# Edge stage of a two-layer graph network: transposes moved from TensorE to DMA, and a rearranged preparation

**Profiler page.** The page is one execution under the profiler, slowest core; times in us unless marked ns, Lnnn a source line. Parts: engine busy times, 40 slices in busy tenths (PEclk is TensorE's granted clock), DMA queues, the critical chain, the costliest instruction groups (busy, mean ns, idle before and its releaser), DMA issues. The chain is left out here.

```text
span 3192.7 us, 58172 instructions
## 1 busy us (share of the span) xinstructions
PE 2940.0 (92%) x15785; PEld 1797.2 (56%) x15785; DVE 2564.1 (80%) x8771; ACT 1856.4 (58%) x4210; POOL 1781.3 (56%) x1691
## 2 busy tenths in 40 slices
PE   6888999799999977999999999999999999996774
PEld 4555666466666644555555555555555555553442
DVE  7999898755555566888888888888888888877996
ACT  3444554355555534666666666666666666655886
POOL 2777577577777735444445444544444454413776
PEclk9999999899999988999999999999999999998998
DMA  5888997556556545555555555555555555536985
GB/s 168 275 273 271 330 320 245 156 191 202 202 192 210 195 158 167 188 192 179 181 196 185 181 186 197 179 185 189 192 179 181 197 184 182 186 109 204 278 276 164
DMA packets 343600, 648.29 MB, mean 203 GB/s; under 512 B 43230, under 2 KB 250762, under 8 KB 343462
## 3 DMA queue, kind: packets, MB, share of 16 engines
q1 hardware_dynamic: 261174, 411.39, 38.5%
q0 software_dynamic: 75744, 232.45, 22.9%
q10 hardware_dynamic: 6544, 2.89, 0.4%
HBM read 338.64 MB, written 322.05 MB: 207 GB/s over the span
## 5 line engine op out<-in xcount | busy, mean ns | idle before, releaser
L1197 POOL TENSOR_TENSOR u_hc<-u_hc 128x1536 f32<-128x1536 f32 x98 | 270.3, 2758 | 650.0 <-DVE u_h L1360 541.0
L1000 PE MATMUL bank<-w_node,xT 128*128 128x384 f32 x1564 | 568.1, 492 | 26.0 <-ACT bank L617 25.8
L1562 PE MATMUL bank<-xh,w1h 128*128 128x512 f16 x1568 | 468.8, 381 | 10.8 <-DVE xl L1387 5.3
L1562 PE MATMUL bank<-xl,w1h 128*128 128x512 f16 x1568 | 467.3, 380 | 0.0
L1562 PE MATMUL bank<-xh,w1l 128*128 128x512 f16 x1568 | 467.3, 380 | 0.0
L1274 ACT ACTIVATE hidT<-bank,b1c 128x512 f32<-128x512 f32 x392 | 269.2, 687 | 335.9 <-PE bank L1562 297.4
L1381 DVE TENSOR_SCALAR hidT<-bank,b1c 128x512 f32<-128x512 f32 x392 | 294.3, 751 | 184.6 <-PE bank L1562 184.3
L617 ACT ACTIVATE bank<-bias_all 128x512 f32<-128x512 f32 x391 | 234.2, 599 | 339.0 <-DVE H L710 338.5
L1000 PEld LDWEIGHTS bank<-w_node,xT 128*128 128x128 f32 x1564 | 281.2, 192 | 177.0 <-ACT bank L617 29.7
L1328 ACT ACTIVATE o_row<-h_row,row_nb,row_r 128x256 f32<-128x256 f32 x390 | 222.2, 593 | 256.2 <-DMA h_row<-hc_tab 256.2
L1577 PE MATMUL bank<-hidT,w2f 128*64 128x256 f32 x3136 | 360.1, 381 | 7.8 <-issue 1.8
(11 more groups left out here) (298 smaller groups left out, 5996.3 us busy)
## 6 DMA issues: line engine op xcount, KB each, us to landing
hc_tab<-H SPq DMA_DIRECT2D x78, 960.0 KB
er<-edge_tab SPq DMA_DIRECT2D x98, 512.0 KB
X<-in_x SPq DMA_DIRECT2D x78, 640.0 KB, 4.8
h_row<-hc_tab SPq DMA_DIRECT2D x97, 512.0 KB, 7.7
out_x<-o_row SPq DMA_DIRECT2D x97, 512.0 KB, 2.7
hc_tab<-zero_row SPq DMA_DIRECT2D x10, 4032.0 KB, 18.1
hc_tab<-zero_row SPq DMA_DIRECT2D x9, 3840.0 KB, 17.9
edge_tab<-u_x SPq DMA_DIRECT2D x98, 256.0 KB, 4.2
```

What stands on the lines that cost most here:

```text
L1000: ins = t_.matmul(p[:, 0:384], xT[t // 2 % XR][:, t % 2, c * P:(c + 1) * P], w_node[:, c, :], start=False, stop=c == 1, skip_group_check=True)
L1197: g.tensor_tensor(c, c, u_hc[s][:, :, MULT:MULT + 3].unsqueeze(3).to_broadcast([P, 4, 3, P]), ALU.mult).then_inc(u_scaled, 1)
L1562: ins = t_.matmul(bank[2 + m % 2][:, :], w[:, c, m * P:(m + 1) * P], xx[s][:, c, :], start=n == 0, stop=n == 5)
```

**Starting point.**

| | before |
|---|---|
| median time | 3195.02 us |
| profiled execution's own time | 3194.64 us |
| its span in the trace | 3192.7 us |
| TensorE (PE) busy | 2940.0 us (92%) |
| VectorE (DVE) busy | 2564.1 us (80%) |
| ScalarE (ACT) busy | 1856.4 us (58%) |
| GpSimd (POOL) busy | 1781.3 us (56%) |
| mean granted TensorE clock | 0.977 of full speed |

**Reference program.**

```python
x = layernorm(x + layer0(x, ...))      # mean of neighbours, W_mean, W_ego, W_nb, gate

def head(w1, bb1, w2, bb2, a1, aab1, a2, aab2):          # for each of 4 heads
    feats = maximum(x @ w1 + bb1, 0.0) @ w2 + bb2        # 256 -> 256 -> 64
    x_cat = concatenate([feats[row], feats[col], elem[:, None]], axis=1)
    hid = maximum(x_cat @ a1 + aab1, 0.0)
    e1 = leaky_relu((hid @ a2 + aab2)[:, 0], 0.2)
    w = exp(e1 - max(e1))
    pooled = segment_sum(w[:, None] * feats[col], row)
    return pooled / (segment_sum(w, row) + 1e-10)[:, None]

x = layernorm(x + concat(heads))
```

**Modification.** In the edge stage ScalarE writes the high part eh (scaled, float16) straight from the normalized rows u_x, edge by edge, and VectorE the low part el. SyncE then issues two DMA transposes a unit that turn them into xh and xl, and TensorE's `turn` is gone; the two banks it used become two more for `hidden`. `low` and `high` move in their engines' rounds, and SyncE's round is reordered, with the load of H rows first. In the preparation VectorE waits for src alone, makes the constants itself, and builds the one-hot planes by 16 compares of all digits with one constant; GpSimd copies the records; the loads of x and the first matmuls of the node stage's banks are issued here; ScalarE's wait for its weights moves to the end of the node stage. The last stage reuses semaphores for its loads.

Preparation, the core:

```diff
-                for to, vec in ((tmp_i[:, 0, :], src), (tmp_i[:, 1, :], dst), (ew[:, :], edge_weight)):
-                    sp.dma_start(to[:, 0:EC], vec[0:P * EC].rearrange("(p t) -> p t", p=P)).then_inc(key_sem, 16)
+                sp.dma_start(tmp_i[:, 0, 0:EC], src[0:P * EC].rearrange("(p t) -> p t", p=P)).then_inc(key_sem, 16)
+                sp.wait_ge(const_ready, 1)
+                sp.dma_start(tmp_i[0:ER, 0, EC:ET], src[P * EC:E].unsqueeze(1)).then_inc(key_sem, 16)
+                for to, vec in ((tmp_i[:, 1, :], dst), (ew[:, :], edge_weight)):
+                    sp.dma_start(to[:, 0:EC], vec[0:P * EC].rearrange("(p t) -> p t", p=P)).then_inc(ends_sem, 16)
+                    sp.dma_start(to[0:ER, EC:ET], vec[P * EC:E].unsqueeze(1)).then_inc(ends_sem, 16)
...
+                for h in range(XB):
+                    sp.dma_start(X[h][:, :, :], x_main[:, h * HALF:(h + 1) * HALF, :]).then_inc(x_in[h], 16)
...
+                pool.wait_ge(ends_sem, 64)
+                hop.done(g.tensor_copy(rec[:, :, 0], tmp_i[:, 0, :]))
+                hop.done(g.tensor_copy(rec[:, :, 1], tmp_i[:, 1, :]))
+                hop.done(g.tensor_copy(rec[:, :, 2], ew[:, :]))
...
-                dve.wait_ge(key_sem, 96)
...
+                st.done(v.tensor_tensor_scan(count_up[:, :], one_row[:, :], one_row[:, :], 0.0, ALU.mult, ALU.add))
...
+                st.done(v.tensor_scalar(ident[:, :], column[:, 0:P], iota_p[:, :], None, ALU.is_equal))
+                st.done(v.tensor_scalar(below[:, :], column[:, 0:P], iota_p[:, :], None, ALU.is_gt))
+                dve.wait_ge(key_sem, 32)
...
-                    v.tensor_tensor(oh4[:, n, :, :], nib[:, n, :].unsqueeze(2).to_broadcast([P, ET, 16]),
-                                    iota_d[:, 0:16].unsqueeze(1).to_broadcast([P, ET, 16]), ALU.is_equal)\
-                        .then_inc(planes_ready, 1)
...
+                for k in range(16):
+                    v.tensor_scalar(oh4[:, :, k, :], nib[:, :, :].rearrange("p n (g t) -> p (n g) t", t=8), float(k),
+                                    None, ALU.is_equal).then_inc(planes_ready, 1)
...
+                pe.wait_ge(in_sem, loaded)
+                for b in NODE:
+                    ins = t_.matmul(bank[b][:, 0:384], ident[:, :], bias_all[:, 0:384], start=True, stop=True)
+                ins.then_inc(opened, 1)
```

Edge stage, the core:

```diff
+        eh = [tmp(f"eh{s}", [P, 4 * D], F16) for s in range(2)]
+        el = tmp("el", [P, 4 * D], F16)
+        xh = [tmp(f"xh{s}", [P, 8, P], F16) for s in range(2)]
+        xl = [tmp(f"xl{s}", [P, 8, P], F16) for s in range(2)]
+        HB = (2, 3, 0, 1)
...
+                def turn_h(u, s):
+                    sp.wait_ge(t_high, u + 1)
+                    if after(u, 2):
+                        sp.wait_ge(w1_ready, u * 8 - 8)
+                    sp.sem_inc(sp_hop, 1)
+                    sp.dma_start_transpose(xh[s][:, :, :], eh[s][:, :]).then_inc(h_turned[s], 16)
+
+                def turn_l(u, s):
+                    sp.wait_ge(t_low, u + 1)
+                    if after(u, 2):
+                        sp.wait_ge(w1_ready, u * 8 - 8)
+                    sp.sem_inc(sp_hop, 1)
+                    sp.dma_start_transpose(xl[s][:, :, :], el[:, :]).then_inc(l_turned[s], 16)
...
-                skewed(sp, US, 2, [(keep_f, 4), (keep_o, 4), (keep_x, 0), (load_h, 2)])
+                skewed(sp, US, 2, [(load_h, 2), (keep_o, 4), (turn_l, 1), (keep_f, 4), (keep_x, 0), (turn_h, 0)])
...
                 def high(u, s):
-                    act.wait_ge(t_ready, u + 1)
+                    act.wait_ge(v_x, u * 4 + 4)
                     if after(u, 2):
-                        act.wait_ge(w1_ready, u * 8 - 8)
-                    for c in range(2):
-                        a.activation(xh[s][:, c, :], bank[c][:, :], ACT.Copy, scale=X_UP).then_inc(t_high, 1)
+                        act.wait_ge(h_turned[s], (u - s) * 8)
+                    a.activation(eh[s][:, :], u_x[s][:, :, :].rearrange("p k d -> p (k d)"), ACT.Copy, scale=X_UP)\
+                        .then_inc(t_high, 1)
...
-                                    (features_1, 3), (root, 0), (relu_2, 2), (norm, 0), (relu_4, 2), (norm_o_2, 3),
-                                    (seed_1, 3), (high, 1), (norm_o_3, 3), (relu_6, 2)])
+                                    (features_1, 3), (root, 0), (relu_2, 2), (norm, 0), (relu_4, 2), (high, 0),
+                                    (norm_o_2, 3), (seed_1, 3), (norm_o_3, 3), (relu_6, 2)])
...
                 def low(u, s):
-                    for c in range(2):
-                        dve.wait_ge(t_high, u * 2 + (c + 1))
-                        v.scalar_tensor_tensor(out=xl[s][:, c, :], in0=bank[c][:, :], scalar=X_UP,
-                                               in1=xh[s][:, c, :], op0=ALU.mult, op1=ALU.subtract)\
-                            .then_inc(t_low, 1)
+                    dve.wait_ge(t_high, u + 1)
+                    if after(u, 1):
+                        dve.wait_ge(l_turned[1 - s], (u + s) * 8)
+                    v.scalar_tensor_tensor(out=el[:, :], in0=u_x[s][:, :, :].rearrange("p k d -> p (k d)"),
+                                           scalar=X_UP, in1=eh[s][:, :], op0=ALU.mult, op1=ALU.subtract)\
+                        .then_inc(t_low, 1)
...
-                skewed(dve, US, 2, [(stat, 0), (feat_1, 4), (relu_1, 2), (scale, 0), (most_so_far, 3), (feat_0, 3),
-                                    (relu_3, 2), (dots_0, 3), (last_feat, 3), (relu_5, 2), (low, 1), (dots_1, 3), (relu_7, 2)])
+                skewed(dve, US, 2, [(stat, 0), (low, 1), (feat_1, 4), (relu_1, 2), (scale, 0), (most_so_far, 3), (feat_0, 3),
+                                    (relu_3, 2), (dots_0, 3), (last_feat, 3), (relu_5, 2), (dots_1, 3), (relu_7, 2)])
...
-                def turn(u, s):
-                    pe.wait_ge(v_x, u * 4 + 4)
-                    if after(u, 1):
-                        pe.wait_ge(t_low, u * 2)
-                    else:
-                        pe.wait_ge(rows_read, 4)
-                    for c in range(2):
-                        for k in range(4):
-                            ins = t_.transpose(bank[c][:, k * P:(k + 1) * P], u_x[s][:, k, c * P:(c + 1) * P],
-                                               ident[:, :])
-                    ins.then_inc(t_ready, 1)
...
                 def hidden(u, s, m):
                     if m == 0:
-                        pe.wait_ge(t_low, u * 2 + 2)
+                        pe.wait_ge(h_turned[s], (u - s) * 8 + 16)
                         if isinstance(u, int) and u == 0:
                             pe.wait_ge(w1_scaled, 1)
-                    if m > 1 or after(u, 1):
-                        pe.wait_ge(act_hid if m % 2 == 0 else dve_hid, u * 4 + m // 2)
+                    if m > 3 or after(u, 1):
+                        pe.wait_ge(act_hid if m % 2 == 0 else dve_hid, u * 4 + (m // 2 - 1))
                     n = 0
                     for w, xx in ((w1h, xh), (w1l, xh), (w1h, xl)):
+                        if m == 0 and xx is xl:
+                            pe.wait_ge(l_turned[s], (u - s) * 8 + 16)
                         for c in range(2):
-                            ins = t_.matmul(bank[2 + m % 2][:, :], w[:, c, m * P:(m + 1) * P], xx[s][:, c, :],
+                            ins = t_.matmul(bank[HB[m % 4]][:, :], w[:, c, m * P:(m + 1) * P],
+                                            xx[s][:, :, :].rearrange("p (k c) e -> p c k e", c=2)[:, c, :, :],
                                             start=n == 0, stop=n == 5)
                             n += 1
                     ins.then_inc(w1_ready, 1)
...
                 skewed(pe, US, 2, [(hidden_0, 1), (features_0_1, 2), (hidden_1, 1), (hidden_2, 1), (scores_0, 2),
-                                   (hidden_3_4, 1), (turn, 0), (hidden_5, 1), (scores_1, 2), (hidden_6, 1),
-                                   (hidden_7, 1)])
+                                   (hidden_3_4, 1), (hidden_5, 1), (scores_1, 2), (hidden_6, 1), (hidden_7, 1)])
```

More of the change, by code:

```diff
@@ L115, in build @@
         bank = [ctx.enter_context(nc.psum_tensor(f"bank{i}", [P, 512], F32)) for i in range(8)]
+        NODE = (1, 2, 3)
         U = D + P
@@ L189, in build @@
         in_sem, key_sem, edge_sem = sem("inputs_loaded"), sem("keys_loaded"), sem("edge_weights_loaded")
+        ends_sem = sem("ends_and_weights_loaded")
         const_ready = sem("const_ready")
+        opened = sem("opened")
         c_zeroed = sem("c_zeroed")
         CLEARS = 19
+        XB = 3
+        rows = ExitStack()
+        X = [rows.enter_context(nc.sbuf_tensor(f"X{s}", [P, HALF, D], F32)) for s in range(XB)]
+        x_in = [sem(f"x_in{s}") for s in range(XB)]
+        x_main = x[0:P * NT].rearrange("(p t) d -> p t d", p=P)
         nib_i = tmp("nib_i", [P, 4, ET], I32)
-        nib = tmp("nib", [P, 4, ET], F16)
-        oh4 = tmp("oh4", [P, 4, ET, 16], F16)
+        ETP = (ET + 7) // 8 * 8
+        nib = tmp("nib", [P, 4, ETP], F16)
```

(107 more changed lines are left out.)

11 lines of the change are left out of this document (1 added, 10 removed).

**Effect.** Change in run time: +2.6%.

| | before | after |
|---|---|---|
| median time | 3194.51 us | 3277.18 us (3267.17 to 3306.08) |
| ratio, 95% interval | | 1.0265 (1.0237 to 1.0293) |
| span of the profiled execution | 3192.7 us | 3283.1 us |

Times are medians of all runs of a kernel; a ratio leaves out runs more than 1.5% above the fastest of the same kernel.

The account below looks back on a forecast made before the run. TensorE, busy 99.62 of 100 us, was taken to bound the edge stage. Transposes removed, new waits and earlier preparation summed as 3195 - 94 + 8 - 14 = 3095 us; forecast 3097, 8 times in 10 within 3072 to 3190.

Parts of the forecast that it names:

- TensorE fills the edge stage, at 16.88 us a unit: Edge stage: TensorE sets the pace, busy 99.62 of 100 us, one of the 98 units taking 16.88 us.
- its eight transposes leave its list: Edge stage: the change takes the eight float32 transposes of a unit, 8 of its 104 records, off TensorE.
- what they cost, 0.87 us a unit, comes off the time: Edge stage: transposes cost 0.87 us a unit (own record 1.04), 85 to 102 us over 98 units, all on the path.
- some 8 us cover the new waits: Edge stage: some 8 us taken off the gain for new waits, as VectorE gets busier.
- VectorE at 91% still fits: Edge stage: VectorE, needing about 14.5 us of a unit before, would be about 91% busy after the change.
- each transpose is issued early enough to hide its latency: Edge stage: each DMA transpose is issued about a unit ahead of its use, so its latency should be hidden.
- a DMA transpose has no price in the rows: Edge stage: no profile row prices a DMA transpose; the prediction named this its strongest way to slower.
- the way to slower: Edge stage: two transposes add 9 us to the DMA engines' 9.5, unit 18.5 us, kernel near 3340; any slower result 0.16.
- the preparation gains about 14 us: Preparation: waiting for src alone, 16 constant compares and early loads of x start the node stage about 14 us sooner.

**Why the prediction was wrong.**

- **That TensorE fills the edge stage, at 16.88 us a unit, and that its eight transposes leave its list.** Right: they left, and TensorE's busy time fell from 2940.0 to 2865.2 us.
- **That what they cost, 0.87 us a unit, comes off the time: the step that failed.** It holds only if TensorE stays the engine that never waits. TensorE's second score products of a unit need the seed, with which ScalarE writes their bias into the score banks. The change put the high part, 1.05 us on ScalarE, between the fifth relu and this seed, and took away the transposes that had covered part of that chain. TensorE then stood still for 1.59 us at the second scores in 95 of the 98 units (154.8 us over the stage, against 3.0 before). That is the main cause of the loss: in undisturbed stretches a unit took 17.69 us instead of 16.88, and 98 x 0.81 = 79 us of the 109.5 that the edge stage lost are that. With an eighth of the turned bytes (the rest of the rows' parts not turned) the unit stayed at 17.68 us; with the seed put directly behind the relu as well it fell to 16.84; with VectorE's low part also back behind the first dot products, to 16.36, and to the same 16.36 with the full transposes, at 98.69% busy TensorE. So it is the new order of the rounds on ScalarE and VectorE that held the unit.
- **That some 8 us cover the new waits, and that VectorE at 91% still fits.** TensorE's idle time in the edge stage grew by 173 us (13.0 to 186.1), 151.8 of it at the second scores. VectorE reached 95% in a disturbed stretch: its score products were stretched from 0.29 us to 0.49 on average over the stage by GpSimd's products. Sums of busy time did not show this, since they take each instruction at its old length and place.
- **That each transpose is issued early enough to hide its latency.** Right but for the start: TensorE waited for a transpose ahead of its first hidden matmul (18.7 us, where the kernel before waited 5.3 for VectorE's low part) and for the low part's in the first two units (11.5 us in all), and not again.
- **That a DMA transpose has no price in the rows, and would cost the kernel only by filling the DMA engines.** They were not full: 0.78 of their time over the irregular stretch, where 0.56 was used before. In the steady stretch of the kernel with the seed and the low part put back, two transposes a unit cost, as an estimate, about 0.78 x 16.36 - 0.56 x 16.88 = 3.3 us of all 16 engines, not the 9 us of the way to slower. There is a second limit, GpSimd's gathers: GpSimd waited 557.1 us for them (108.9 before), its products slid onto VectorE's work, and the units became irregular, 17.96 against 17.69 us. The last gather of a unit landed 8.8 us after its issue in that stretch and 7.2 before, on average over every second unit, for which the trace shows it. This limit is close behind the first: with the seed alone put back ahead of the high part, the wait at the second scores went, TensorE waited for VectorE's last relu instead, a unit still took 17.6 us and the kernel 3254.0. With the seed moved, cutting the transposes to an eighth took the kernel from 3254.0 to 3191.4 us (34 us between the fastest runs), so the traffic has a part in it; in the kernel as changed the same cut gave only 11 us (3277.2 to 3265.8), because the seed still held the unit.
- **That the preparation gains about 14 us.** Right: the new preparation with the old edge stage took 3179.33 us, ratio 0.9951.

The terms of the prediction add up to 3095 us, where 3097 was forecast; nothing hangs on the difference.

Even with the seed and the low part put back, the gain over 16.88 was 0.52 us a unit, not 0.87. By the starts of TensorE's instructions, the hidden matmuls of a unit took 10.70 us of its stream instead of 10.53, the score products 1.86 instead of 1.79, and TensorE waited 0.19 us instead of 0.07. Why the matmuls took longer stays open.

What also stays open: what starts and ends an irregular stretch. With the seed moved and the low part put back it ended after some 33 units in one execution with full transposes, and after some 61 in one with small ones, so the traffic alone doesn't decide it; the four runs of the kernel with full transposes spread from 3183 to 3397 us. SyncE's round, with the load of H rows first, was not tried by itself.

**What to carry to other kernels.**

When work leaves an engine that is full, list what the next engine must do between two of its instructions, and check that this chain fits into what is left: here most of the wait of 1.59 us could be read from the rounds: four ScalarE rows (0.69, 1.05, 0.59, 0.68 us, or 2.85 us from the start of the first to the scores) stand against 1.3 us of TensorE work. Put what releases the full engine, here the seed, ahead of work that is needed a round later. A first repair that gains little (here 3277.2 to 3254.0 us) does not refute its theory when a second limit lies right behind; look for a stretch in which the second is quiet, and compare unit lengths there.

**What the runs showed of the hardware.**

- VectorE instructions with both inputs in SBUF were held up while GpSimd worked on SBUF: with the gathers issued ahead of the products, the shift of 4 columns took 3.40 us instead of 0.16 and ended with GpSimd's product; in the kernel after, the score products took up to 2.88 us instead of 0.29, and the low part 2.13 instead of 1.19. GpSimd is held up too: its second product took 2.03 us instead of 1.27 beside that low part. Instructions that read a bank beside SBUF kept 0.87 us a pair, and four 32x32 transposes 1.79. The Trainium skill, page "SBUF — State Buffer", section "Who interferes with whom", says that a VectorE instruction with two SBUF inputs contends with a GpSimd instruction that reads SBUF, and that issue order decides who blocks. These traces agree for the low part, which began during GpSimd's first product and ended 1.1 us behind it; the shift was issued 0.6 us ahead of the product, while GpSimd still issued a gather, and waited for the product all the same.
- A DMA transpose of 128 x 1024 float16 (256 KB) landed in 3.0 us at the earliest and in 5.2 (high part) and 6.6 us (low part) at the median of the kernel after, and its packets are small: 206,977 more packets under 512 B for 98 pairs, about 2,100 a unit, or some 250 B each. If the two transposes of a unit take 3.3 us of all engines (0.78 x 16.36 - 0.56 x 16.88, from the DMA shares of two steady stretches), their 512 KB go, as an estimate, at about 159 GB/s. The Trainium skill, page "DMA: Bandwidth & Descriptors", section "Latency and other measured facts", gives 261 GB/s for one kernel's transposes; here it is less.
- 16 compares of 800 float16 elements with a constant took 4.53 us in all, where four compares of 3,136 elements with a broadcast second input had taken 13.43.
